# Two PSUM banks taken in turn for the long chain of products in a routed expert layer

## What was changed

The chain of a slice is in up_ps for even j and in pair_ps for odd j; the product that was in pair_ps is in the other bank. The product of X_B21, once second, is now third, behind the one in gate_ps, and the wait for silu of the slice before stands ahead of it and no longer ahead of the first. VectorE now subtracts for hid_lo before it drains that third product, where it was the other way round.

```diff
--- before.py
+++ after.py
@@ -160,8 +160,10 @@
         wide = x_raw[:, :, :, :].rearrange("p a g n -> p (a g n)")
 
 
+
         up_ps, gate_ps, pair_ps, o_ps = bank("up_ps"), bank("gate_ps"), bank("pair_ps"), bank("o_ps")
         y_ps = [bank(f"y_ps{d}") for d in range(DC)]
+        chain_ps, other_ps = (up_ps, pair_ps), (pair_ps, up_ps)
 
         cond_in, con_a_in, con_b_in, l1_in = sem("cond_in"), sem("con_a_in"), sem("con_b_in"), sem("l1_in")
         routing, onehot_ok, ranks_ok, places_ok = sem("routing"), sem("onehot_ok"), sem("ranks_ok"), sem("places_ok")
@@ -560,21 +562,23 @@
                         if j == 0:
                             pe.wait_ge(x_ok[q], t + 1 if q < DC else t)
 
+                    chain, other = chain_ps[j % 2], other_ps[j % 2]
                     pe.wait_ge(wa_ok, s + 1)
-                    pe.wait_ge(silu_ok, s)
+                    pe.wait_ge(gate1_ok, r)
+                    if j == 0 and prev is None:
+                        pe.wait_ge(silu_ok, s)
+                        pe.wait_ge(hid_f_ok, s)
                     x_there(X_B11)
-                    blocks(up_ps, j, W_A11, X_B11, True).then_inc(prod1_ok, 1)
-                    pe.wait_ge(gate1_ok, r)
-                    x_there(X_B21)
-                    blocks(pair_ps, j, W_A12, X_B21, True).then_inc(prod2_ok, 1)
-                    if j == 0 and prev is None:
-                        pe.wait_ge(hid_f_ok, s)
+                    blocks(chain, j, W_A11, X_B11, True).then_inc(prod1_ok, 1)
                     pe.wait_ge(gate2_ok, r)
                     x_there(X_T1)
                     blocks(gate_ps, j, W_S1, X_T1, True).then_inc(prod5_ok, 1)
+                    pe.wait_ge(silu_ok, s)
+                    x_there(X_B21)
+                    blocks(other, j, W_A12, X_B21, True).then_inc(prod2_ok, 1)
                     pe.wait_ge(one_ok, r + 1)
                     x_there(X_T2)
-                    blocks(up_ps, j, W_S2, X_T2, False).then_inc(chain6_ok, 1)
+                    blocks(chain, j, W_S2, X_T2, False).then_inc(chain6_ok, 1)
 
                     if j == 0 and prev is not None:
                         outputs(prev, G, G - 1, False)
@@ -590,14 +594,14 @@
                         down_part(d_t, G, at, d)
                     pe.wait_ge(half_ok, r + 1)
                     x_there(X_T3)
-                    blocks(up_ps, j, W_S3, X_T3, False).then_inc(chain7_ok, 1)
+                    blocks(chain, j, W_S3, X_T3, False).then_inc(chain7_ok, 1)
                     down_part(d_t, G, at, DC - 1)
                     pe.wait_ge(five_ok, r + 1)
                     x_there(X_B22)
                     blocks(gate_ps, j, W_S4, X_B22, False).then_inc(gate_ok, 1)
                     pe.wait_ge(up2_ok, r + 1)
                     x_there(X_T4)
-                    blocks(up_ps, j, W_A22, X_T4, False).then_inc(up_ok, 1)
+                    blocks(chain, j, W_A22, X_T4, False).then_inc(up_ok, 1)
                 if tail:
                     outputs(k, G, G - 1, False)
                     down_wait(t, NJ - 1)
@@ -704,7 +708,7 @@
                     bias = w_bias[:, j, :]
                     act.wait_ge(gate1_ok, r)
                     act.wait_ge(prod1_ok, r + 1)
-                    nc.scalar.activation(one[:, :], up_ps[:, 0:HALF], ACT.Identity,
+                    nc.scalar.activation(one[:, :], chain_ps[j % 2][:, 0:HALF], ACT.Identity,
                                          bias=bias[:, 1:2]).then_inc(one_ok, 1)
                     if j:
                         split_hid(t, G, j - 1)
@@ -720,7 +724,7 @@
                     nc.scalar.activation(five[:, :], gate_ps[:, 0:HALF], ACT.Copy).then_inc(five_ok, 1)
                     act.wait_ge(gate2_ok, r)
                     act.wait_ge(chain6_ok, r + 1)
-                    nc.scalar.activation(half[:, :], up_ps[:, 0:HALF], ACT.Identity,
+                    nc.scalar.activation(half[:, :], chain_ps[j % 2][:, 0:HALF], ACT.Identity,
                                          bias=bias[:, 1:2]).then_inc(half_ok, 1)
                     weights_down(m)
                     if j == 1:
@@ -742,7 +746,7 @@
                     if j == NJ - 1 and not tail:
                         split_block(t + 1, X_T2)
                     act.wait_ge(up_ok, s + 1)
-                    nc.scalar.activation(silu[:, j % 2, 0:HALF], up_ps[:, 0:HALF], ACT.Silu,
+                    nc.scalar.activation(silu[:, j % 2, 0:HALF], chain_ps[j % 2][:, 0:HALF], ACT.Silu,
                                          bias=bias[:, 0:1]).then_inc(silu_ok, 1)
                 if tail:
                     split_hid(t, G, NJ - 1)
@@ -985,14 +989,15 @@
                 for j in range(NJ):
                     s, r = NJ * t + j, NJ * k + j
                     m = (j + 1) % NJ
-                    dve.wait_ge(prod2_ok, r + 1)
-                    dve.wait_ge(one_ok, r + 1)
-                    nc.vector.tensor_tensor(gate[:, j % 2, 0:HALF], pair_ps[:, 0:HALF], one[:, :],
-                                            ALU.add).then_inc(gate1_ok, 1)
                     if j:
                         split_hid(t, G, j - 1)
                     else:
                         split_hid(k, G, NJ - 1)
+                    dve.wait_ge(prod2_ok, r + 1)
+                    dve.wait_ge(one_ok, r + 1)
+                    nc.vector.tensor_tensor(gate[:, j % 2, 0:HALF], other_ps[j % 2][:, 0:HALF], one[:, :],
+                                            ALU.add).then_inc(gate1_ok, 1)
+                    if j == 0:
                         split_block(t, X_B22)
                         split_block(t, X_T4)
                     if j == 1:
@@ -1013,7 +1018,7 @@
                         drain_output(k, MADE_AT[j], o_ps)
                     dve.wait_ge(five_ok, r + 1)
                     dve.wait_ge(chain7_ok, r + 1)
-                    nc.vector.tensor_tensor(up2[:, :], up_ps[:, 0:HALF], five[:, :], ALU.add).then_inc(up2_ok, 1)
+                    nc.vector.tensor_tensor(up2[:, :], chain_ps[j % 2][:, 0:HALF], five[:, :], ALU.add).then_inc(up2_ok, 1)
                     weights_down(s + 1, m)
                     if j == 1:
                         y_low(k, G, 0)
```

## The computation

```python
expert = argmax(cond, -1)                      # one of 8, for each batch
up   = x @ W_up[expert].T + b_up[expert]       # 512 -> 1024
gate = x @ W_gate[expert].T + b_gate[expert]
x = x + (silu(up) * gate) @ W_down[expert].T + b_down[expert]
h = x @ As.T                                   # 8 experts of rank 16
x = x + x @ W_base.T + b_base + 2.0 * (cond * h) @ Bs
```

## The kernel as it stood

| | before |
|---|---|
| time, median of 3 runs (lowest, highest) | 2812.62 us (2812.4, 2818.99) |
| the profiled execution: time / span | 2812.19 us / 2810.4 us |
| TensorE matmuls busy | 2618.3 us (93%) |
| VectorE busy | 1808.4 us (64%) |
| ScalarE busy | 1371.4 us (49%) |
| GpSimd busy | 313.7 us (11%) |
| chain that ended last: TensorE / ScalarE / VectorE | 89% / 5% / 2% |
| granted TensorE clock, mean share of full speed | 0.998 |

### Its profile

The page is one execution under the profiler, slowest core; times in us unless marked ns, Lnnn a source line. Parts: engine busy times, 40 slices in busy tenths (PEclk is TensorE's granted clock), DMA queues, the critical chain, the costliest instruction groups (busy, mean ns, idle before and its releaser), DMA issues.

```text
span 2810.4 us, 49772 instructions
## 1 busy us (share of the span) xinstructions
PE 2618.3 (93%) x16172; PEld 2346.2 (83%) x16172; DVE 1808.4 (64%) x2597; ACT 1371.4 (49%) x2355; POOL 313.7 (11%) x388
## 2 busy tenths in 40 slices
PE   6999999999999999999999999999999999999998
PEld 5788888888888888888888888888888888999898
DVE  5676676766677666666666666666666664555555
ACT  3554454544455544554445555545554553433443
POOL 3333333333331000000000000000000000000000
PEclk9999999999999999999999999999999999999999
DMA  6656666666664444443444444444333443333454
GB/s 225 207 194 211 205 226 202 215 211 204 222 211 161 144 131 141 131 136 128 134 132 144 128 132 134 141 135 136 130 130 130 141 140 106 121 123 124 137 172 139
DMA packets 219661, 443.65 MB, mean 158 GB/s; under 512 B 60752, under 2 KB 60880, under 8 KB 219472
## 3 DMA queue, kind: packets, MB, share of 16 engines
q1 hardware_dynamic: 201024, 375.51, 41.0%
q0 software_dynamic: 18432, 67.12, 6.9%
q10 hardware_dynamic: 144, 0.28, 0.0%
HBM read 375.70 MB, written 67.11 MB: 158 GB/s over the span
## 4 chain that ended last, share of the span: by engine, by line
PE 89%; ACT 5%; issue 2%; DVE 2%; DMA 1%; SPq 0%; DVEq 0%; ACTq 0%
PE up_ps L457 10%; PE y_ps L457 8%; PE y_ps L458 8%; PE y_ps L459 8%; PE up_ps L459 8%; PE up_ps L458 8%; PE o_ps L457 6%; PE o_ps L458 6%; PE o_ps L459 6%; PE gate_ps L457 5%; PE gate_ps L459 5%; PE gate_ps L458 5%; ACT silu L745 3%; PE pair_ps L458 2%; PE pair_ps L457 2%
## 5 line engine op out<-in xcount | busy, mean ns | idle before, releaser
L457 PE MATMUL up_ps<-x_hi,w_hi 128*128 128x256 f32 (+2 forms) x1952 | 575.3, 295 | 166.5 <-ACT silu L745 138.5
L892 DVE TENSOR_TENSOR w_lo<-w_raw,w_hi 128x1792 fp32r<-128x1792 f32 (+1 forms) x281 | 517.4, 1841 | 176.6 <-ACT w_hi L635 173.9
L459 PE MATMUL up_ps<-x_hi,w_lo 128*128 128x256 f32 (+2 forms) x1952 | 561.2, 287 | 0.0
L458 PE MATMUL up_ps<-x_lo,w_hi 128*128 128x256 f32 (+2 forms) x1952 | 560.2, 287 | 0.0
L457 PEld LDWEIGHTS up_ps<-x_hi,w_hi 128*128 128x128 f32 x1952 | 368.4, 189 | 219.8 <-issue 188.8
L737 ACT ACTIVATE silu<-up,w_bias 128x256 f32<-128x256 f32 x208 | 106.3, 511 | 706.6 <-DVE up L1016 706.6
L635 ACT ACTIVATE w_hi<-w_raw 128x1792 fp32r<-128x1792 f32 (+1 forms) x281 | 429.0, 1527 | 32.6 <-DMA w_bias<-we_dram 31.9
L457 PE MATMUL y_ps<-hid_hi,d_hi 128*128 128x512 f32 (+2 forms) x1120 | 421.2, 376 | 1.1 <-DVE hid_lo L892 1.1
L459 PE MATMUL y_ps<-hid_hi,d_lo 128*128 128x512 f32 (+2 forms) x1120 | 419.8, 375 | 0.0
L458 PE MATMUL y_ps<-hid_lo,d_hi 128*128 128x512 f32 (+2 forms) x1120 | 419.7, 375 | 0.0
L458 PEld LDWEIGHTS up_ps<-x_lo,w_hi 128*128 128x128 f32 x1952 | 368.0, 189 | 11.4
(11 more groups left out here) (129 smaller groups left out, 4552.3 us busy)
## 6 DMA issues: line engine op xcount, KB each, us to landing
w_raw<-we_dram SPq DMA_DIRECT2D x433, 256.0 KB, 2.8
w_raw<-sums SPq DMA_DIRECT2D x208, 512.0 KB, 3.6
w_raw<-we_dram SPq DMA_DIRECT2D x208, 384.0 KB, 4.4
x_raw<-xt_dram SPq DMA_DIRECT2D x132, 256.5 KB
made<-we_dram POOLq DMA_DIRECT2D x64, 512.0 KB, 4.4
sums<-made POOLq DMA_DIRECT2D x64, 512.0 KB, 3.9
out<-late SPq DMA_DIRECT2D x128, 256.0 KB, 4.5
w_bias<-we_dram SPq DMA_DIRECT2D x283, 3.0 KB, 4.4
```

Of the source, the lines that this page charges most:

```text
L457: nc.tensor.matmul(ps, left_hi, right_hi, start=start, stop=False, skip_group_check=more)
L458: nc.tensor.matmul(ps, left_hi, right_lo, start=False, stop=False, skip_group_check=more)
L459: return nc.tensor.matmul(ps, left_lo, right_hi, start=False, stop=stop, skip_group_check=more)
L892: nc.vector.tensor_tensor(out, raw, hi, ALU.subtract).then_inc(done, 1)
```

## Timing with the edit

Run time went down by 4.1%.

The changed kernel takes 2698.55 us (median of 4 runs, 2691.74 to 2701.5) against 2813.02 us before (median of 4, 2812.4 to 2818.99). The ratio is 0.9585, 95% interval 0.9561 to 0.9609: 114 us less. The profiled execution took 2696.01 us, span 2694.2 us, granted clock 0.995 (0.998 before).

A forecast was written before the change was run, and what follows sets the result against it. Whole tiles were taken as bound by TensorE (93% busy), stopped by one wait for silu. 2812.6 - 162 (slice changes) + 10 (tile heads) + 8 (hid_lo) = 2669 us; predicted 2670 us, range 2650 to 2706.

The forecast's parts named there:

- the main term: Slice changes inside whole tiles: TensorE's wait for silu vanishes, 0.89 us at each of 182 changes, 162 us saved.
- The head of a tile: First slice of each tile: X_T1's product, moved to second, waits 1.4 us for x_lo; 0.37 us each, 10 us lost.
- The wait for hid_lo: Down products in three slices of eight: TensorE arrives before hid_lo is ready, some tenths of a us, 8 us lost.
- The third place: Inside a tile: the product silu holds back comes 1.4 us later, silu over 0.65 us after TensorE would start.
- The strongest way to slower: Silu, multiply, hid_hi, hid_lo set the slice; 0.89 us return before down products, heads cost 10 us: 2823 us; slower 0.02.

## Looking back

### Why the prediction held, and which of its terms were off

Predicted were 2670 us, range 2650 to 2706, faster. Measured were 2698.55 us: the direction and the main term were right, and the time lies 29 us above the point, near the top of the range.

**The main cause, predicted and shown.** The forecast was that TensorE, 0.89 us late at each of 182 slice changes inside a tile because its first product wrote the PSUM bank that silu was reading, would no longer be late when it wrote the other bank: 162 us. The matmul starts of the two traces give 163.5 us. With the wait for silu put back ahead of the first product, and all else of the change kept, the kernel took 2828.12 us: the whole 4% gain comes from TensorE no longer waiting there. In the changed kernel TensorE starts the next slice 0.11 us after the last matmul of the chain has started, 0.2 us before silu even begins. The page "PSUM — Partial Sum Buffer" of the Trainium skill, section "PSUM bank collisions raise a hardware error", tells why the wait could not simply be dropped: two engines must not be in one bank and partition range at once, while on different banks they run side by side. The trace agrees with the second half, TensorE writing up_ps while ScalarE reads pair_ps; no run here tried the first.

**The head of a tile: right mechanism, undersized.** Forecast was that moving the product of X_T1 from third to second would make TensorE wait 1.4 us for its x_lo at each tile and cost 0.37 us more than before, 10 us in 26 tiles. The wait is there (1.40 us idle ahead of the product), and with x_lo of X_T1 made earlier the kernel took 2679.75 us. But the heads cost 24 us. The 16 late tiles, in which GpSimd is still, paid 0.62 us each: the forecast took 0.63 us for a subtraction that lasts 0.69, and left out 0.15 us from its end to the matmul and the slower restart after a wait. The nine tiles before them, in which GpSimd adds up weights, paid 1.4 us each: the subtraction takes up to 1.2 us there, and some of these heads were followed by a stretch of half clock (last section). The first tile paid 1.2 us.

**The wait for hid_lo: right, a little small.** 8 us were forecast, 12 measured. The step that VectorE's new order, the subtraction for hid_lo ahead of the drain, would protect the down products was right: with the old order in the changed kernel the time was 2742.23 us, while in the kernel before the new order changed nothing (ratio 1.0001).

**A term that was not in the sum.** The product in gate_ps, now second in each slice, waits for VectorE to have drained gate_ps: 12 us in slices 1 to 7, three quarters of it in the first ten tiles. The prediction had looked at silu and at x_lo as things that a product taken earlier could meet, and not at this drain. The three misses, 14, 4 and 12 us, less 1.5 us that the main term gave more, make up the 29.

**What most of the misses have in common.** The rows of the sum were read between 1505 and 1565 us, where GpSimd is still, and applied to all 26 tiles. With GpSimd's arithmetic left out and its transfers kept, the kernel took 2670.72 us, and all tiles after the first took the 81 us of the late ones. That this is the forecast number is in part luck: the kernel before also paid some 7 us in these tiles, which the arithmetic left out takes away too, and they cover terms that were too small in the late tiles as well, such as 0.62 us at a head for 0.37. VectorE had run longer there before the change, but idle time covered most of it: tiles 2 to 10 of the kernel before cost only 7 us more than as many late ones, those of the changed kernel 23.

**The third place was not needed.** The prediction said that silu would be over 0.65 us after the start of a slice, and took the third place, 1.4 us after it, as given. The same number says that second place, at 0.7 us, would nearly do. With the banks in turn and the product that waits for silu in second place, the kernel took 2681.26 us, 17 us faster than the change as it was made.

The strongest way to slower that was named, in which the chain silu, multiply, hid_hi, hid_lo sets the slice and the whole gain comes back ahead of the down products, did not come about: these stood 14 us over the cadence. Even with VectorE's old order they stood 57 us over it, about a third of the gain.

### What to carry to other kernels

When the last product of a step and the first of the next go to one PSUM bank, the reader of that bank is on TensorE's path; alternating two banks takes it off. A single product of other work in between, 0.7 us long, hid all but 0.13 us of 0.89 here, and a second one cost more than it hid. Whatever is moved forward on the bottleneck engine meets its inputs earlier: list all of them, drains of its bank included, and not only the one that the change is about. And read the durations of a sum from every phase in which the code runs: what idle time hides in a slack kernel becomes a wait once the slack is gone.

### What the runs showed of the hardware

**VectorE and GpSimd.** While GpSimd computes, VectorE's operations of 128x512 whose inputs are both in SBUF take up to 1.28 us instead of 0.69 (x_lo, hid_lo, y_lo), and w_lo (128x1792) up to 2.6 instead of 2.03; those with an input in PSUM do not (drain of o_ps at most 0.693 us in the same stretch). Each of the long subtractions for x_lo, hid_lo, y_lo and d_lo, 55 in the kernel before and 81 in the changed one, overlaps a GpSimd operation. A GpSimd operation of 0.73 us took up to 2.5 us in turn. The page "SBUF — State Buffer" of the Trainium skill, section "SBUF: two separate sides", gives the rule: a VectorE operation with two SBUF inputs and a GpSimd operation that reads SBUF hold one shared port pair in turn, each for its whole length. Both traces agree.

**TensorE's clock.** Past the first whole tile, the profiled execution of the changed kernel had four stretches of half clock among its early tiles; those of the kernel before and of the one without GpSimd's arithmetic had none there. Two of the four, each with the window ahead of it (window, its length, busy us and counts of TensorE matmuls, its weight loads, VectorE, ScalarE and GpSimd, granted clock, DMA share, GB/s):

```profile
421.00:424.90 3.90, 1.40 (x12) 1.41 (x12) 3.80 (x6) 3.34 (x6) 3.39 (x4) 1.00 0.97 315
424.90:428.40 3.50, 3.50 (x14) 3.10 (x13) 3.50 (x6) 1.90 (x4) 0.26 (x1) 0.51 0.52 204
```

```profile
841.30:844.80 3.50, 1.41 (x12) 1.24 (x12) 3.40 (x5) 3.34 (x7) 3.27 (x4) 1.00 0.91 288
844.80:848.20 3.40, 3.40 (x15) 3.21 (x15) 3.40 (x7) 2.19 (x4) 1.19 (x2) 0.50 0.71 278
```

Each follows the head of a tile at which TensorE sat idle 2.1 to 2.5 us for an x_lo that came late; then the granted clock was 0.5, the lower level of 1.2 GHz, for 3.4 us although TensorE was busy throughout. Four times 3.4 us at half clock make about 7 us, an estimate, and part of the 28 that went with GpSimd's arithmetic. So a wait can cost more than its own length.

The length of the idle time alone does not decide it. Two other heads of the same execution, idle 2.5 us each, kept the full clock, and the heads of its late tiles, idle 1.4 us, were never followed by such a stretch. But with the wait for silu put back, three early heads idle 0.9 us and, one product later, 1.3 to 1.9 us were; with the product that waits for silu in second place, one idle 1.3 us was. With VectorE's old order there were six such stretches, with x_lo of X_T1 made earlier one. What tells these heads apart is open. The page "TensorE: Matmul & The Clock Gate" of the Trainium skill, section "What's actually happening", puts it as a gate that lowers the clock after idle time and opens with activity. These rows agree that idle time comes first and that the full clock returns while TensorE is busy.
